# Moving the adds, flat masks and normalisation among VectorE and GpSimd in a graph-attention layer

### Which function is being tuned?

```python
h_prime = (x @ weight.T).reshape(n, heads, f_out)
alpha_src = jnp.sum(h_prime * att_src, axis=-1)
alpha_dst = jnp.sum(h_prime * att_dst, axis=-1)
C = alpha_src[None, :, :] + alpha_dst[:, None, :]
adj_t = adj_matrix.T[..., None]
tau = adj_t * jnp.exp(jnp.maximum(0.2 * C, C))
tau_sum = jnp.sum(tau, axis=1, keepdims=True)
att_weights = tau / tau_sum
z = jnp.einsum('mnh,nhf->mhf', adj_t * att_weights, h_prime)
z = z.reshape(n, heads * f_out) + bias
x = _layernorm(x + z, axis=-1)        # (x - mean) / sqrt(var + 1e-5)
```

### Which lines change?

Three things move. In a pass after the first, VectorE's adds of the previous pass's halves come right after its compares of the fourth group (second and third group in passes 1 and 2), ahead of that iteration's AND; before, they came after the fifth group's AND. The XOR that makes the flat mask of group i - 2 comes ahead of the compares of group i, not behind. Rows of all chunks but the last are normalised by GpSimd, right after the inverse standard deviation, instead of by VectorE in groups 24 and 26. ScalarE's order and all sizes stay.

```diff
+    def add_group(k):
+
+        return min(turn_group(k), 3)
@@ GpSimd, end of the loop over chunks
                 inverse_std(c - 1, slice(0, BLOCKS[c - 1]))
+
+                pool.wait_ge(rstd_ready, c)
+                for j in range(BLOCKS[c - 1]):
+                    last = nc.gpsimd.tensor_scalar(x_res[:, j], x_res[:, j], mv[:, j, 0:1], rstd[:, j],
+                                                   ALU.subtract, ALU.mult)
+                last.then_inc(out_ready, 1)
@@ VectorE
+            def add_all_halves(k):
+                for n in range(len(pairs(k))):
+                    add_halves(k, n).then_inc(bank_free, 1)
+
             def finish_step(k, g):
...
-                if g == turn_group(k + 1):
-                    for n in range(len(pairs(k))):
-                        add_halves(k, n).then_inc(bank_free, 1)
...
-                if g == 24:
-                    dve.wait_ge(rstd_ready, c + 1)
-                    normalise(slice(0, nb // 2))
-                if g == 26:
-                    normalise(slice(nb // 2, nb)).then_inc(out_ready, 1)
@@ VectorE, main loop
             for i in range(EARLY, NG * NPS):
                 k, g = i // NG, i % NG
+                xor_adj(i - 2)
                 compare(k, g)
+                if k and g == add_group(k):
+
+                    add_all_halves(k - 1)
                 for r in range(NPE, NP):
...
-                xor_adj(i - 2)
                 and_adj(i - 1)
                 if k:
                     finish_step(k - 1, g)
```

### Where does the old version spend its time?

The page is one execution under the profiler, slowest core; times in us unless marked ns, Lnnn a source line. Parts: engine busy times, 40 slices in busy tenths (PEclk is TensorE's granted clock), DMA queues, the critical chain, the costliest instruction groups (busy, mean ns, idle before and its releaser), DMA issues.

```text
span 1499.2 us, 60658 instructions
## 1 busy us (share of the span) xinstructions
PE 1363.1 (91%) x28478; PEld 1350.0 (90%) x28478; DVE 1375.2 (92%) x1570; ACT 1340.5 (89%) x1084; POOL 118.2 (8%) x120
## 2 busy tenths in 40 slices
PE   6888899989899899899899989989989998998996
PEld 5888899989899899899899989989989998998995
DVE  6999899899799899889979979989997997997997
ACT  3999999999799799889979979989997997997993
POOL 1100010010000011000001000000200000200001
PEclk9899999999999999999999999999999999999998
DMA  9998599961778694377877267769437786912000
GB/s 195 185 186 179 82 139 122 115 108 46 136 69 72 90 134 87 123 67 73 105 98 103 68 127 73 71 88 140 74 92 109 67 109 75 135 54 77 3 3 21
DMA packets 80918, 146.12 MB, mean 97 GB/s; under 512 B 3337, under 2 KB 69531, under 8 KB 80539
## 3 DMA queue, kind: packets, MB, share of 16 engines
q0 software_dynamic: 50688, 67.12, 49.8%
q1 hardware_dynamic: 29664, 73.87, 14.2%
q10 hardware_dynamic: 315, 1.25, 0.3%
HBM read 326.24 MB, written 17.31 MB: 229 GB/s over the span
## 4 chain that ended last, share of the span: by engine, by line
ACT 40%; PE 31%; DVE 18%; issue 7%; DMA 3%; SPq 0%; DVEq 0%
ACT masks_raw L483 39%; PE psum L904 20%; DVE masks_raw L555 8%; PE psum L908 7%; DVE masks_raw L690 5%; PE psum L913 5%; DVE masks_raw L699 3%; DMA vals_dram<-vals 2%; ACT vals L457 1%; DMA drow<-first_dst_scores_dram 0%; DVE x_res L754 0%; DVE stage L713 0%; DMA vals<-in_xT_dram 0%; PE psum L873 0%; DVE x_res L740 0%
## 5 line engine op out<-in xcount | busy, mean ns | idle before, releaser
L904 PE MATMUL psum<-vals,masks_raw 128*128 128x132 f16 (+1 forms) x16384 | 1334.7, 213 | 107.6 <-DVE stage L716 45.4
L483 ACT ACTIVATE masks_raw<-drow,s_steep 128x1408 fp8e4<-128x1408 f32 (+1 forms) x977 | 1300.8, 1420 | 120.6 <-PE psum L913 100.2
L904 PEld LDWEIGHTS psum<-vals,masks_raw 128*128 128x128 fp8e4 x16384 | 1162.8, 97 | 116.0 <-DVE masks_raw L690 62.1
L908 PE MATMUL psum<-vals,adj 128*128 128x132 f16 x4448 | 812.7, 223 | 2.5 <-issue 2.5
L690 DVE TENSOR_TENSOR masks_raw<-masks_raw,adj 128x2816 uint16<-128x2816 uint16 (+1 forms) x384 | 602.4, 1569 | 5.0 <-issue 4.4
L555 DVE TENSOR_SCALAR masks_raw<-drow,s_neg 128x1408 fp8e4<-128x1408 f32 (+1 forms) x559 | 502.8, 924 | 90.8 <-PE psum L913 87.4
L908 PEld LDWEIGHTS psum<-vals,adj 128*128 128x128 fp8e4 x4448 | 433.3, 97 | 4.4 <-issue 4.4
L913 PE MATMUL psum<-vals,masks_raw 128*128 128x66 f16 x4616 | 290.6, 192 | 1.0 <-issue 0.8
L913 PE MATMUL psum<-vals,adj 128*128 128x66 f16 x2872 | 279.7, 193 | 1.4 <-issue 1.4
L913 PEld LDWEIGHTS psum<-vals,masks_raw 128*128 128x128 fp8e4 x4616 | 279.6, 96 | 1.4 <-issue 1.3
L913 PEld LDWEIGHTS psum<-vals,adj 128*128 128x128 fp8e4 x2872 | 223.8, 97 | 1.6 <-issue 1.6
(11 more groups left out here) (71 smaller groups left out, 170.2 us busy)
## 6 DMA issues: line engine op xcount, KB each, us to landing
adj<-in_adj_dram POOLq DMA_DIRECT2D x80, 704.0 KB, 11.3
vals<-vals_dram SPq DMA_DIRECT2D x40, 792.0 KB, 5.0
drow<-dst_scores_dram SPq DMA_DIRECT2D x10, 1408.0 KB, 8.7
vals_dram<-vals SPq DMA_DIRECT2D x16, 792.0 KB, 7.6
adj<-in_adj_dram POOLq DMA_DIRECT2D x16, 576.0 KB, 46.0
vals<-in_xT_dram SPq DMA_DIRECT2D x8, 512.0 KB, 6.9
x_res<-in_x_dram SPq DMA_DIRECT2D x5, 704.0 KB, 4.8
out_dram<-x_res SPq DMA_DIRECT2D x4, 704.0 KB, 6.6
```

What stands on the lines that cost most here:

```text
L483: last = nc.scalar.activation(masks[:, place(i), h, t, 0:width(k)], d[:, h], ACT.Sigmoid, scale=STEEP, bias=s_steep[:, n, hh:hh + 1], satu ...
L904: nc.tensor.matmul(psum[:, bank, o:o + w], masks[:, place(i), h, t, js], vals[:, n, h, 0:w], start=n == 0 and o == 0, stop=False, skip_gro ...
L908: return nc.tensor.matmul(o, adj8[:, n, js], vals[:, n, :, VA:VT], start=False, stop=n == NT - 1, skip_group_check=True)
```

### What were the times without the change?

| | |
|---|---|
| median of 3 runs | 1505.66 us (1501.28 to 1511.08) |
| the profiled execution | 1501.05 us, span 1499.2 us, mean granted clock 0.973 |
| PE busy | 1363.1 us (91%) |
| DVE busy | 1375.2 us (92%) |
| ACT busy | 1340.5 us (89%) |
| POOL busy | 118.2 us (8%) |
| chain that ended last | ACT 40%, PE 31%, DVE 18%, issue 7%, DMA 3% |

### Faster or slower?

Run time went down by 2.9%.

The changed kernel took 1461.93 us (median of 4 runs, 1459.95 to 1464.65), against 1506.07 us of the kernel before beside it: ratio 0.9708, 95% interval 0.9672 to 0.9743, so 44 us less. The profiled execution took 1462.39 us, its span is 1460.6 us.

What follows compares the result with a forecast made beforehand. Three big engines were taken as nearly level, each about 90% busy, so gains come from stretches where one holds up the others. 39 + 8 + 6 + 2 = 55 us off 1505.7 gives 1450.7, say 1452 us, range 1430 to 1480.

Steps and rivals of the forecast that it cites:

- The turn, 39 us: Between passes: VectorE's adds come 3.9 us earlier, shortening TensorE's pause; ten turns counted of eleven, 39 us gained.
- its clock, 8 us: TensorE's restart after the pause: a shorter pause avoids part of the halved clock, about 0.8 us a turn, 8 us.
- VectorE's last add: Before nine passes TensorE was said to stand still for this add, 45.4 us in all, up to 5.9 us each.
- The flat masks, 6 us gained: TensorE's 40 short waits, 30.1 us: an earlier XOR removes most, but waits for the next AND often replace them; 6 us.
- Normalisation, 2 us gained: Row normalising moved to GpSimd: takes at most 18 us off VectorE, counted as 2 us less GpSimd's access cost.
- The rival that did not come: At most turns VectorE waits for ScalarE's copies and TensorE starves: about 1528 us; slower by over 1%, chance 0.03.

### Why was the prediction right in time and wrong in two of its terms?

The prediction was 1452 us in a range of 1430 to 1480, mainly from a shorter pause at the turn between passes; the kernel took 1462 us, against 1506 before. The direction and the mechanism of the main term held. Two terms of the sum did not: the one for the turn, in the whole change, and the one for the flat masks.

The main cause is the move of VectorE's adds. With the adds alone moved, the kernel took 1454.6 us, ratio 0.9681 (0.9661 to 0.9702). With everything but the adds changed it took 1503.0 us, ratio 0.9997 (0.9988 to 1.0006). TensorE cannot start a pass until VectorE has added the high halves out of the first pair of PSUM banks. Those adds stood behind two ANDs and a compare that nobody needed yet, because TensorE already held the masks of two groups; with the ANDs behind them, TensorE's waits for ANDs stayed at 23.4 us, 23.2 before. Moved ahead, the adds cut the pauses charged to them from 45.4 us (nine) to 10.7 us (eight) in all. ScalarE's and VectorE's waits for a free place in the mask ring fell with them, from 100.2 to 51.9 us and from 87.4 to 38.8 us:

```profile
ACT masks_raw L487 <- PE psum L920: 51.9, 38, 3.2
DVE masks_raw L559 <- PE psum L920: 38.8, 33, 3.6
```

**The turn, 39 us, and its clock, 8 us.** The prediction moved the adds by 3.9 us at ten turns and gave 8 us for the halved clock behind them. With only the adds moved, the two terms together, 47 us, meet the 49 us measured; the pauses shrank by 34.7 us, 3.9 a turn over nine turns. In the whole change they were too large: the pause fell from 5.0 to 2.8 us, 2.2 us a turn instead of 3.9, so 20 us over nine turns, and the clock still fell at seven of the nine. The step that failed here took each part's gain as independent of the others. That the total of 55 us still came near the 44 measured is in part luck: TensorE's waits for flat masks fell by 18.7 us where 6 were counted, in exchange for the longer pauses.

The prediction also has TensorE wait for VectorE's last add. It restarts behind the first pair's: before the change at 750.49 us, with the last add beginning at 751.35. The sum did not depend on it, as all the adds moved together.

**The clock's price was shown by itself.** With ten useless matmuls put into each of nine pauses of the kernel before, the granted clock around the restart at 750 us read 1.00 where it had been 0.63 and 0.52 (0.52 is nearly all at 1.2 GHz), and the kernel took 1494.9 us, ratio 0.9944 (0.9929 to 0.9959). The first add's place in VectorE's order had not moved. Time at 1.2 GHz, by the mean granted clocks 0.973 and 0.985 (twice what is missing to 1, times the span), fell from 81 to 45 us, for 9 us gained; at three of the nine turns the clock still fell. With the adds alone moved the longest such pause was 1.9 us and the clock stayed full at all nine turns. In the Trainium skill, "TensorE: Matmul & The Clock Gate", section "What's actually happening", the default state is the throttled one and activity releases it; by that rule filling the pause should keep the clock up, and the trace agrees at six of the nine turns.

**The flat masks, 6 us gained, were the wrong sign.** The prediction counted TensorE's 30.1 us of short waits for flat masks as partly recoverable. With adds and XOR both moved and VectorE normalising, the kernel took 1465.5 us, 11 us more than with the adds alone, ratios 0.9744 (0.9728 to 0.9760) and 0.9681. The waits did shrink, 29.2 to 15.4 us, but TensorE's pauses at the turns grew from 10.7 to 22.0 us. The sum stayed level, 39.9 and 37.4 us. The reading of this is that between turns TensorE does not set the pace, so it only reached the turn sooner, and the restart hangs on VectorE's order. The shape of the idle time changed with it. With the adds alone, 41 waits of up to 1.5 us and eight pauses of up to 1.9 us left the clock at 2.4 GHz from 330 to 1395 us. With the XOR moved too, the nine pauses are 1.8 to 2.9 us long and the clock fell behind six of them, as behind this one:

```profile
737.04 0.38 PE L911 MATMUL psum<-vals,masks_raw 128*128 128x132 f16 x2 [2.92 <-DVE stage L720]
```

That the clock carries part of this loss was shown: with about 1 us of useless matmuls in each of these pauses the ratio went from 0.9744 to 0.9710 (0.9693 to 0.9726), over half of the loss. For the rest there is a candidate in VectorE's own time. The XOR needs the result of its group's AND, and in its new place that AND is often the instruction just ahead. At 75 of the 106 XORs it starts about 1.65 us after the AND, where the instruction behind an AND otherwise starts after 1.54; that adds up to 7.9 us. VectorE's busy time rose from 1375.7 to 1380.8 us and its idle time before the XORs from 0 to 2.4. Whether this costs the kernel time was not tested. The rest may be clock too (0.9710 and 0.9681 overlap in their intervals), or the later compares.

It is open too why the XOR's cost is hardly seen where GpSimd normalises: 0.9695 without and 0.9708 with it, intervals overlapping. With adds and normalisation moved and the XOR left in its place, the kernel took 1458.6 us. Its pauses are 16.6 us in all and the clock fell at four of nine turns, against 25.6 us and seven turns in the whole change.

**Normalisation, 2 us gained, was not resolved.** GpSimd's place in the change was worth 0.4% beside the earlier XOR and -0.1% without it, each within the intervals. It takes 53 instructions off VectorE. By itself that lowered VectorE's busy time by 9 to 10 us (1380.8 to 1370.9 beside the earlier XOR, 1375.7 to 1366.8 without it). The whole change shows only 4 us, 1375.2 to 1370.9, because the earlier XOR put 4 to 5 us back. One chunk freed 3.0 us, and the other instructions of that stretch grew by 0.9 us. At five turns of the whole change VectorE waited for ScalarE's copies, 0.6 to 1.1 us each, where without GpSimd's part it waited 0.2 us at one, so some of the freed time went into waiting. GpSimd needed 2744 ns on the mean for what VectorE does in 338. The Trainium skill, "SBUF — State Buffer", section "Who interferes with whom", says that a VectorE instruction with two SBUF inputs contends with GpSimd's reads, and that the two engines exclude each other on the shared port. In the changed kernel the longer ANDs and XORs (1615 to 1653 and 1758 ns), which have two such inputs, agree in direction. With the XOR back behind the compares they hardly grew beside GpSimd (ANDs 1611 to 1623 ns, XORs 1609 to 1610). There the compares grew (939 to 984 ns), and GpSimd's instructions took 3391 ns. So which instruction pays depends on the order, and there the trace does not follow the two-input rule. No run had GpSimd work without VectorE's beside it, so how much of the 2744 ns is waiting is not known.

**The rival that did not come.** The prediction's way to a slower kernel was VectorE waiting for ScalarE's copies at most turns. It does wait now, but little: 13.0 us in all against 7.5 before, of which 4.4 and 5.2 are at the end of the kernel. At the first two turns it is 2.8 and 1.4 us, later 0.6 to 1.1 us at five turns and nothing at four.

### What carries over to other kernels?

When one engine stands still at a stage boundary, find the instruction that releases it and look at what stands ahead of that instruction in its own engine's order; work that the waiting engine does not need yet belongs behind it. Here that cost nothing else: TensorE's waits for the delayed ANDs stayed at 23 us. Be slow to count the waits of an engine that does not set the pace: here shortening them by 14 us lengthened its pauses at the boundaries by 11 us, and the clock fell behind six of nine of these where it had not fallen before. When an instruction is moved, look whether it lands right behind the one whose result it reads. Parts of a change that look additive should be timed apart: one part alone gave the ratio 0.9681 and all three 0.9708, with intervals that overlap, so two of the three parts together brought nothing that can be seen.

### What did the runs show of the hardware that was not expected?

Adding ten useless fp32 matmuls (2.5 us together; the trace has 20 records of 275 ns, two for each) to nine pauses made a kernel 9 us faster, by holding the granted clock at 1.00 at six of the nine turns, where it had fallen at all nine, at one of them to 0.52. A pause of 2.9 us was followed by 0.50 in one kernel, pauses of at most 1.9 us by 1.00 in another. But these lengths are no bound: in the changed kernel one of 2.93 us was followed by 1.00, and with adds and normalisation moved one of 1.95 us by 0.57. An instruction of VectorE that waits for the AND just ahead of it started some 0.11 us later (1.65 us after the AND's start, not 1.54) than one that does not. A 128x128 fp32 tensor-scalar took 2744 ns on GpSimd beside a busy VectorE, and 338 ns on VectorE.
